# An LSTM over image rows: one write of the hidden row read by three taps, and input products for four rows at a time

### What is the reference?

```python
h = conv(x, w_i2s * mask, kernel 1x3)        # 96 -> 192 channels, left tap and masked centre
h = shuffle(h); h_rows = h.transpose(2, 0, 1, 3)
def step(carry, h_row):
    _h, c = carry
    s = conv(_h, w1, kernel 3, padding 1) + h_row     # 48 -> 192 channels, three taps
    o, f, i, g = split(sigmoid(s), 4)
    c = f * c + i * g
    _h = o * tanh(c)
    return (_h, c), _h
out_h = scan(step, h_rows)                   # 16 rows, one after another
x = x + conv(out_h, w_skip * mask_skip, 1x1) + b_skip
```

### Which lines change?

The hidden row is written once. The weights of the middle tap come in a tile of their own (two DMAs), and each gate takes three products over the hidden row. The input products are made for rows 1 to 4, 5 to 8, 9 to 12 and 13 to 15, of up to 128 columns, one pair and tap after each row of the four before; rows 1 to 4 are made ahead of row 1. Banks alternate by four rows. The skip products and VectorE's side work are placed anew.

```diff
-SKIP_ROWS = ((0, 4), (4, 8), (8, 11), (11, 15), (15, 16))
-STAT_ROWS = ((0, 11), (11, 15), (15, 16))
+SKIP_ROWS = ((0, 8), (8, 12), (12, 15), (15, 16))
+ADD_ROWS = (11, 13)
+STAT_ROWS = ((0, 12), (12, 15), (15, 16))
+        ws_mid = sb("ws_mid", [GM, NGATE, FEAT])
+        taps = (ws[:, 0, :, :], ws_mid[:], ws[:, 1, :, :])
-        REFL_PLAN = (None, None, None, (0, 3), (3, 6), (6, 8), (8, 10), (10, 12), (12, 14), (14, 16)) + (None,) * 6
+        SHORT_ROWS = (0,) + (1,) * 10 + (0,) * 5
+        IDLE_ROWS = (0,) + (3,) * 7 + (2, 3, 3, 2, 1, 2, 2, 3)
+        REFL_PLAN = (None,) * 3 + tuple((j, j + 2) for j in range(0, H, 2)) + (None,) * 5
-        def gf_bank(r): return 2 * (r % 2)
-        def io_bank(r): return 2 * (r % 2) + 1
+        CHUNK = 4
+        def gf_bank(r): return 2 * ((r - 1) // CHUNK % 2)
+        def io_bank(r): return gf_bank(r) + 1
+        def gate_cols(r, n=1): return slice((r - 1) % CHUNK * BW, ((r - 1) % CHUNK + n) * BW)
     sync:
+            for rows, source in ((slice(0, FEAT), lstm_d[G1:GM, first:middle]), (slice(FEAT, GM), lstm_d[FEAT:GM, middle:end])):
+                sp.dma_start(ws_mid[rows, :, :].rearrange("p q m -> p (q m)"), source).then_inc(ws_loaded, 16)
     tensor:
+            def input_gates(r, n, pair, tap):
+                if r > CHUNK:
+                    pe.wait_ge(o_done, r - CHUNK)
+                x = image[:, :, r:r + n, :]
+                for q in pair:
+                    if tap:
+                        last = mm(gate_out(r, q, n), wi[:, 1, q, :], x, start=True, stop=False, skip_group_check=True)
+                    else:
+                        last = mm(gate_out(r, q, n)[:, :, :, 1:W], wi[:, 0, q, :], x[:, :, :, 0:W - 1], start=False,
+                                  stop=False, skip_group_check=True)
...
+            INPUT_PARTS = [(pair, tap) for pair in ((G, F), (I, O)) for tap in (1, 0)]
             def hidden_gates(r):
                 for pair in ((G, F), (I, O)):
                     if G in pair:
-                        pe.wait_ge(hid_first, r)
                         pe.wait_ge(hid_done, r)
-                    for q in pair:
-                        mm(gate_out(r, q), ws[:, 1, q, :], hid[:, r, :, 2:W + 2], start=False, stop=False, ...)
-                    for q in pair:
-                        last = mm(gate_out(r, q), ws[:, 0, q, :], hid[:, r, :, 0:W], start=False, stop=True, ...)
+                    for tap in range(3):
+                        for q in pair:
+                            last = mm(gate_out(r, q)[:, :, 0, :], taps[tap][:, q, :], hid[:, r, :, tap:tap + W], start=False, stop=tap == 2, ...)
...
-            keep_warm(7, 11)
+            keep_warm(7, 9)
-            input_gates(0)
-            keep_warm(7, 3)
-            input_gates(1)
-            keep_warm(7, 3)
+            for pair, tap in INPUT_PARTS:
+                input_gates(0, 1, pair, tap)
+            keep_warm(7, 4)
+            for pair, tap in INPUT_PARTS:
+                input_gates(1, CHUNK, pair, tap)
+            keep_warm(7, 1)
             for r in range(1, H):
                 hidden_gates(r)
-                if r + 1 < H:
-                    input_gates(r + 1)
+                ahead = CHUNK * ((r - 1) // CHUNK + 1) + 1
+                if ahead < H:
+                    input_gates(ahead, min(CHUNK, H - ahead), *INPUT_PARTS[(r - 1) % CHUNK])
...
-                if r < 10:
-                    keep_warm(7, 4)
-                elif r < 15:
-                    keep_warm(5, 3)
-                else:
-                    keep_warm(gf_bank(14), 3)
+                keep_warm(at, IDLE_ROWS[r])
+                keep_warm(at, SHORT_ROWS[r], T)
     vector, beside the rows:
+                if r in ADD_ROWS:
+                    add_skip(ADD_ROWS.index(r))
                 if r == 11:
                     low_part(0, 0, 1)
-                    low_part(0, 1, 0)
                 if r == 13:
-                    low_part(0, 1, 1)
                     separate_sums()
+                if r == 14:
+                    low_part(0, 0, 0)            # before: in row 10, with round_b2(0)
...
-                if r == 15:
-                    low_part(0, 1, 2)
-                    split_b2(1)
-                if r == 14:
-                    dve.wait_ge(skip_add, 3)
+                if r == 15:
+                    dve.wait_ge(skip_add, 2)
                     image_stats(0, 0)
                     image_stats(0, 1).then_inc(gn_part, 1)
-                    round_b2(1)
-                    split_b2(0)
...
-                tt(hid[0:FEAT, r + 1, :, 1:W + 1], o, c_tanh, ALU.mult).then_inc(hid_first, 1)
-                if r + 1 < H:
-                    tt(hid[G1:GM, r + 1, :, 0:W], o, c_tanh, ALU.mult).then_inc(hid_done, 1)
+                tt(hid[0:FEAT, r + 1, :, 1:W + 1], o, c_tanh, ALU.mult).then_inc(hid_done, 1)
     vector, behind the rows:
             last.then_inc(gn_part, 1)            # image_stats(1, b)
+            low_part(0, 1, 0)
             add_skip(len(SKIP_ROWS) - 1)
...
             last.then_inc(gn_step, 1)            # bn_aggr
+            low_part(0, 1, 1)
             dve.wait_ge(gn_mm, 1)
...
             last.then_inc(gn_step, 1)            # gn_square
+            round_b2(0)
+            round_b2(1)
             dve.wait_ge(gn_mm, 2)
...
+            low_part(0, 1, 2)
             for b in range(B):
                 dve.wait_ge(mix_tr, b + 1)
                 norm_stats(0, b)
...
                     make_shift(l, 1)
+                    split_b2(0)
+                    split_b2(1)
                     normalise_heads(l, 0)
```

More of the change, by code:

```diff
@@ L189, in build @@
         gate = sb("gate", [128, TILES, NE])
-        lstm_first, lstm_loaded, x_loaded, const_loaded, vec_loaded = (sem(n) for n in (
-            "lstm_first", "lstm_loaded", "x_loaded", "const_loaded", "vec_loaded"))
+        lstm_first, lstm_loaded, ws_loaded, x_loaded, const_loaded, vec_loaded = (sem(n) for n in (
+            "lstm_first", "lstm_loaded", "ws_loaded", "x_loaded", "const_loaded", "vec_loaded"))
         att_loaded = [sem(f"att_loaded{l}") for l in range(LAYERS)]
@@ L196, in build @@
         hid_zeroed, idle_set, masked_w, setup = (sem(n) for n in ("hid_zeroed", "idle_set", "masked_w", "setup"))
-        gf_mm, i_mm, o_mm, gf_done, i_done, o_done, kept_done, cell_done, tanh_done, hid_first, hid_done = (sem(n) for n in (
-            "gf_mm", "i_mm", "o_mm", "gf_done", "i_done", "o_done", "kept_done", "cell_done", "tanh_done", "hid_first", "hid_done"))
+        gf_mm, i_mm, o_mm, gf_done, i_done, o_done, kept_done, cell_done, tanh_done, hid_done = (sem(n) for n in (
+            "gf_mm", "i_mm", "o_mm", "gf_done", "i_done", "o_done", "kept_done", "cell_done", "tanh_done", "hid_done"))
         skip_mm, skip_add = sem("skip_mm"), sem("skip_add")
@@ L264, in _ @@
             sp.dma_start(lstm_w[:, LSTM_FIRST:], lstm_d[:, LSTM_FIRST:]).then_inc(lstm_loaded, 16)
+            first, end = LSTM_AT["ws"]
+            middle = (first + end) // 2
+            for rows, source in ((slice(0, FEAT), lstm_d[G1:GM, first:middle]), (slice(FEAT, GM), lstm_d[FEAT:GM, middle:end])):
+                sp.dma_start(ws_mid[rows, :, :].rearrange("p q m -> p (q m)"), source).then_inc(ws_loaded, 16)
             sp.dma_start(const[:, :], const_d).then_inc(const_loaded, 16)
@@ L357, in _ @@
                 act.wait_ge(gf_mm, r + 1)
-                nc.scalar.activation(zero_gf[:, :, 1], bank[gf_bank(r)][0:GM, 0:BW], ACT.Sigmoid).then_inc(gf_done, 1)
+                nc.scalar.activation(zero_gf[:, :, 1], bank[gf_bank(r)][0:GM, gate_cols(r)], ACT.Sigmoid).then_inc(gf_done, 1)
                 act.wait_ge(i_mm, r + 1)
@@ L361, in _ @@
                     act.wait_ge(cell_done, r)
-                nc.scalar.activation(i_kept[:, :, 0], bank[io_bank(r)][0:FEAT, 0:BW], ACT.Sigmoid).then_inc(i_done, 1)
+                nc.scalar.activation(i_kept[:, :, 0], bank[io_bank(r)][0:FEAT, gate_cols(r)], ACT.Sigmoid).then_inc(i_done, 1)
                 act.wait_ge(o_mm, r + 1)
-                nc.scalar.activation(out_gate[G1:GM, :], bank[io_bank(r)][G1:GM, 0:BW], ACT.Sigmoid).then_inc(o_done, 1)
+                nc.scalar.activation(out_gate[G1:GM, :], bank[io_bank(r)][G1:GM, gate_cols(r)], ACT.Sigmoid).then_inc(o_done, 1)
                 act.wait_ge(cell_done, r + 1)
@@ L375, in _ @@
                                          ).then_inc(refl_copied, 1)
-                if r == 10:
+                if r == 12:
                     copy_image(0)
@@ L517, in _, with gate_out @@
             G, F, I, O = range(NGATE)
-            def gate_out(r, q):
+            def gate_out(r, q, n=1):
                 at = gf_bank(r) if q in (G, F) else io_bank(r)
                 rows = slice(0, FEAT) if q in (G, I) else slice(G1, GM)
[L523 to L530, removed]
-                    for q in pair:
-                        mm(gate_out(r, q), wi[:, 1, q, :], x, start=True, stop=False, skip_group_check=True)
```

(69 more changed lines are left out.)

### What did one profiled run look like?

The page is one execution under the profiler, slowest core; times in us unless marked ns, Lnnn a source line. Parts: engine busy times, 40 slices in busy tenths (PEclk is TensorE's granted clock), DMA queues, the critical chain, the costliest instruction groups (busy, mean ns, idle before and its releaser), DMA issues.

```text
span 152.0 us, 3843 instructions; the slowest of 8 cores (150.6 to 152.0 us)
## 1 busy us (share of the span) xinstructions
PE 142.6 (94%) x1509; PEld 117.9 (78%) x1509; DVE 92.9 (61%) x366; ACT 82.3 (54%) x225; POOL 19.9 (13%) x40
## 2 busy tenths in 40 slices
PE   6999899999789799999999999999999899999991
PEld 5667567778466478876789999988677678999990
DVE  3147887877778769743238857796277413853711
ACT  3033556675477375747545545856662754564541
POOL 7612000000001300001040141000000104014000
PEclk9999999999999999999999999999999999999998
DMA  5999950000000000000000000000000000000001
GB/s 142 204 299 306 335 192 0 6 0 4 0 4 2 0 0 0 4 0 4 0 0 0 4 0 2 0 4 2 0 0 4 0 0 0 4 0 0 4 0 52
DMA packets 1377, 6.01 MB, mean 40 GB/s; under 512 B 176, under 2 KB 400, under 8 KB 1104
## 3 DMA queue, kind: packets, MB, share of 16 engines
q1 hardware_dynamic: 1200, 5.54, 12.2%
q10 hardware_dynamic: 160, 0.23, 0.7%
HBM read 5.57 MB, written 0.20 MB: 38 GB/s over the span
## 4 chain that ended last, share of the span: by engine, by line
PE 73%; DVE 16%; ACT 5%; issue 3%; POOL 0%; DVEq 0%
PE psum L832 13%; PE psum L515 13%; PE psum L813 5%; PE psum L767 4%; PE psum L817 4%; PE psum L814 4%; DVE i_cell L1074 2%; PE psum L742 2%; PE psum L676 2%; PE psum L680 2%; PE psum L758 2%; ACT cell_tanh L366 2%; PE psum L706 2%; PE psum L751 2%; DVE i_kept L1071 2%
## 5 line engine op out<-in xcount | busy, mean ns | idle before, releaser
L515 PE MATMUL psum<-idle 128*128 128x512 f32 (+1 forms) x113 | 36.5, 446 | 1.2 <-DVE idle L954 1.2
L448 ACT ACTIVATE act_h<-psum,ffn_w 128x256 f32<-128x256 f32 x48 | 22.5, 473 | 18.1 <-PE psum L817 18.1
L832 PE MATMUL psum<-ffn_w,act_h 128*128 128x96 f32 x192 | 27.9, 271 | 0.0
L832 PEld LDWEIGHTS psum<-ffn_w,act_h 128*128 128x128 f32 x192 | 25.0, 191 | 0.1
L515 PEld LDWEIGHTS psum<-idle 128*128 128x128 f32 x113 | 20.7, 205 | 5.0 <-DVE idle L954 1.2
L813 PE MATMUL psum<-xh,w_high 128*128 128x256 f32 x48 | 17.3, 361 | 0.2
L817 PE MATMUL psum<-xl,w_high 128*128 128x256 f32 x48 | 13.8, 288 | 0.0
L310 POOL TENSOR_TENSOR ln_rstd<-ln_var,half_neg 128x2 f32<-128x2 f32 x8 | 5.6, 698 | 61.1 <-DVE ln_var L1136 61.0
L814 PE MATMUL psum<-xh,w_low 128*128 128x256 f32 x48 | 13.5, 280 | 0.0
L416 ACT ACTIVATE neg_high<-psum,const 112x256 fp32r<-112x256 f32 x24 | 9.8, 472 | 4.9 <-PE psum L680 4.8
L431 ACT ACTIVATE probs_T<-psum 128x384 f32<-128x384 f32 x24 | 10.1, 492 | 3.9 <-PE psum L758 3.9
(11 more groups left out here) (177 smaller groups left out, 308.6 us busy)
## 6 DMA issues: line engine op xcount, KB each, us to landing
ffn_w<-in_ffn SPq DMA_DIRECT2D x2, 1544.0 KB, 16.4
att_w<-in_att SPq DMA_DIRECT2D x2, 432.0 KB, 11.9
const<-in_const SPq DMA_DIRECT2D x1, 761.5 KB, 8.4
lstm_w<-in_lstm SPq DMA_DIRECT2D x1, 252.4 KB, 6.9
lstm_w<-in_lstm SPq DMA_DIRECT2D x1, 252.0 KB, 3.8
image<-in_x ACTq DMA_DIRECT2D x1, 192.0 KB, 4.0
out<-out_sb SPq DMA_DIRECT2D x2, 96.0 KB, 1.7
vecs<-in_vecs ACTq DMA_DIRECT2D x1, 34.0 KB, 6.7
```

The source lines that it names most:

```text
L448: nc.scalar.activation(act_h[:, b, i % 3, :], own_bank(b, HIDDEN[i % 2])[:, 0:T], ACT.Gelu, bias=part(ffn_w[l], FFN_AT, "b1")[:, i:i + 1]) ...
L515: mm(bank[at][:, 0:n], idle[:, 0:HALF], idle[:, 0:n], start=True, stop=True)
L832: last = mm(out[:, t, :], act_h[:, b, i % 3, t * HALF:(t + 1) * HALF], part(ffn_w[l], FFN_AT, "w2")[:, i * C:(i + 1) * C], start=False, st ...
```

### How fast was the old version?

| what | value |
|---|---|
| time, median of 3 | 153.68 us (153.65 to 162.05) |
| the profiled execution, its own time | 153.77 us |
| its span in the profile, slowest core | 152.0 us (cores 150.6 to 152.0) |
| granted TensorE clock, that core | 0.996 |
| TensorE busy | 142.6 us (94%) |
| VectorE busy | 92.9 us (61%) |
| ScalarE busy | 82.3 us (54%) |
| GpSimd busy | 19.9 us (13%) |
| filling products L515, in all | 36.5 us |
| chain that ended last | TensorE 73%, VectorE 16%, ScalarE 5%, issue 3% |

### What happened to the run time?

Change in run time: -2.5%.

The changed kernel takes 149.67 us, the median of four runs (149.57 to 150.54), against 153.69 us. The ratio is 0.975, 95% interval 0.971 to 0.980: 4.0 us less. (Runs in which a core was disturbed are left out of the ratios here, though not of the medians and ranges.) The profiled execution took 149.66 us, its span on the slowest core is 147.9 us (cores 146.9 to 147.9), TensorE is busy 139.8 us of it and VectorE 89.7.

What follows compares the result with a forecast made beforehand. The 16-row recurrence was taken as bound by a loop over TensorE, ScalarE and VectorE, with VectorE's side work in it. Sum: -1.1 - 1.5 + 0.7 + 1.0 = -0.9 us; forecast 152.7 us, range 151.0 to 154.3.

Steps and rivals of the forecast that it cites:

- The price of the input products: In the recurrence's rows on TensorE: two input products of 128 columns take about 0.5 us, for 0.36 of eight small ones.
- rows 2 to 11: Rows of the 16-row recurrence, put at 2.1 us each, a saving of 1.1 us.
- the start: Ahead of row 1: eight input products of 128 columns take 1.9 us; fewer fillers return part, so +0.7 us.
- strongest other side: Paired 128-column products overlap: the start costs nothing, all rows reach 1.95, 150.4 us; faster by over 2% had chance 0.11.
- The loop itself: Per row of the recurrence through TensorE, ScalarE and VectorE: 0.22 us less write, 0.09 more tap, net 0.13 us shorter.
- Rows 12 to 15: Last rows of the recurrence: weight splits leave, rows but row 12 fall to about 2.05 us, a saving of 1.5.
- Row 12: In the recurrence: it keeps its wait for the maps, while the other rows to 15 fall to about 2.05 us.
- Behind the rows: After the recurrence: VectorE gets the moved weight splits, 1.0 us more in all.
- The split of 512 columns: Last moved split on VectorE, 0.69 us long, right ahead of the token statistics: costs 0.6 us.
- The smaller splits: The other moved splits on VectorE behind the recurrence: they fit waits but for 0.4 us.
- The two splits of b2: Moved splits on VectorE behind the recurrence: they fit an idle stretch; no cost was given.

### Why was the prediction wrong?

The forecast was 152.7 us, in a range of 151.0 to 154.3, most likely within 2%. The kernel takes 149.67 us, 4.0 us less than before. (The forecast's own sum, 0.9 us off 153.68, gives 152.8.)

The step that failed is the price of the input products over four rows: a pair was put at 0.5 us and takes 0.22, as its two products run side by side on TensorE. With the same products reordered, so that the two of a row had their outputs in the same half of the partitions, the pair took 0.43 us, the rows went back to 2.12 us and the kernel to 151.17, inside the forecast range.

The main cause of the gain is the recurrence: its rows 2 to 15 take 27.97 us instead of 32.39. Several parts of the change make it up, and two that were tried alone do not pay.

- Moving VectorE's side work, with two writes and row-by-row input products kept, brings most rows from up to 2.8 us down to the loop's own 2.07, 2.2 us in all on the slowest core and 2.5 where nothing stalls. It left the kernel at 154.19 us, since most of the gain was lost behind the rows.
- Writing the hidden row once takes a further 1.8 us out of the rows (27.97 against 29.75 in the changed kernel with two writes put back, which took 152.33 us).
- That shows only where TensorE has room. With the single write and its three taps alone, TensorE held most rows, the plain ones at 2.14 us, and the kernel got slower: 156.16 us in its best run, 158.48 in the median. In the changed kernel such a row takes 1.89: 0.14 us less by the input products (0.22 for 0.36) and 0.11 less by half a filling product fewer (1.01 for 1.12). The fewer fillers were not tried by themselves.

Step by step:

- **The price of the input products.** The prediction priced the two products of 128 columns at 0.5 us, from one of 256 columns that took 0.52, as if they ran one after another. They take 0.22 us, because their outputs lie in different halves of the partitions. Hence rows 2 to 11 at 1.96 us on average and not 2.1 (2.55 us saved, not 1.1; the shorter loop below has a part in it), and the eight products ahead of row 1 in 0.98 us and not 1.9: the start cost 0.16 us, not 0.7. The prediction named this very overlap as its strongest other side and gave 150.4 us for it, with a chance of 0.11 for a gain of over 2%. A product of 96 output rows, more than a half, was the wrong row to price from. The trace before could have told: its short products, of 32 columns, already ran side by side. TensorE in three stretches of the kernel before (from and to, length, busy time with the number of matmul records under way, granted clock, DMA share, GB/s), at the input products of row 1:

```profile
8.26:8.30 0.04, 0.03 (x2) 1.00 0.44 173
8.30:8.33 0.03, 0.03 (x2) 1.00 0.00 0
8.33:8.36 0.03, 0.03 (x4) 1.00 1.05 433
```

Records came two at a time, the two of a pair within 0.01 us. In the rows a pair of 32 columns took 0.09 us and one of 128 takes 0.22: batching four rows saves, and the overlap is there at both lengths.
- Of this the Trainium skill, "TensorEngine Tiling (Array Packing)", section Tiling Modes, says that tiles of the array operate independently and can run products in parallel. The trace agrees: 2.4 us of busy time against 4.0 for the same 24 records. Its section Performance Considerations speaks of an overhead that makes a product of few columns no faster than one of about 60. The trace agrees in kind: a pair with a quarter of the columns takes 0.09 us, more than a quarter of 0.22.
- **The loop itself.** The prediction put it 0.13 us shorter: 0.22 for the write, less 0.09 for a third tap. It got 0.21 shorter: where TensorE has little else to do, in rows 10 and 15, the row takes 1.85 us, against 2.06 with two writes. The write was right (0.41 us for two, 0.20 for one in the chains), and so was the tap: from TensorE's first product over the hidden row to the sigmoid of g and f it is 0.51 us with three taps and 0.41 with two. What the sum lacked is that TensorE begins 0.05 us after the one write and 0.15 after the second of two. With two writes it waits for two semaphores, with one for one; whether that is the reason was not tested.
- **Rows 12 to 15.** Forecast 1.5 us less, measured 1.87. Row 12 keeps its 2.55 us, as forecast, since it waits for the maps through ScalarE in both kernels.
- **Behind the rows.** Forecast 1.0 us more, measured 0.55. The split of 512 columns right ahead of the token statistics was put at 0.6. It does advance the chain by 0.60, but in the kernel before VectorE waited for TensorE there, so the statistics begin only 0.44 us later (1.40 us behind the start of VectorE's operation ahead of them, `mixed`, against 0.96). The smaller splits, put at 0.4, cost about 0.15 (from the scan of row 15 to the group variance 3.82 us against 3.67), as most of them fit waits. The two splits of b2 ran in an idle stretch, as forecast: the time from the first normalised token to the first head is 17.41 us, before 17.40.

### What carries over to other kernels?

Two f32 products of 48 output rows whose outputs lie in different halves of the partitions ran side by side here, at 128 columns and at 32. Where only two stand between full-width products, take them from different halves (0.22 us for 0.43); where all eight stood together, another order cost only 0.04 us. Batch short ones (a pair of 32 columns took 0.09 us, one of 128 0.22), and price such pairs from each other, not from a product that needs both halves: whether products of a kind run side by side can be seen in the trace at hand. In a loop over several engines, shortening the loop, freeing the busiest engine and moving side work out had to come together: each of two parts that were tried alone here gave nothing or a loss. And look behind the stretch you shorten, as a wait that grew by 0.4 us there went, on five of eight cores, with a fall of the clock that cost about 1.2.

### What did the runs show of the hardware?

**Clock.** In the kernel with VectorE's side work moved alone and in the changed kernel with two writes put back, TensorE waited 1.1 and then 0.76 us for the normalised tokens. On five of eight cores in each, its granted clock then fell to 0.5, the lower of its two levels (1.2 of 2.4 GHz), for about 3 us. In the changed kernel, with waits of 1.1 and 0.38 us, it fell on none. The other three cores had the same waits and kept their clock, so the waits are not the whole condition. What made the second wait longer is open: VectorE began the second image's normalisation 0.5 us after GpSimd had ended what it waits for, and 0.1 us after it in the changed kernel.

**TensorE without work to issue.** TensorE stood idle for 0.4 to 1.5 us in rows 5 to 8 on some cores, with input products next and nothing named that it waited for: on two cores with the side work moved alone, on four with the single write alone. The changed kernel has one longer row of this kind, of 2.11 us on one core. The number of matmul records does not explain it: 1,498 and 1,629 in the two kernels that stalled, 1,509 in the kernel before, which did not, and 1,439 in the changed one. Whether instructions came too late was not tested.

**Halves and the full width.** In the changed kernel a record of the input products begins 0.10 us after the one before it in its half, but the filling product behind them, of the full width, 0.20 us after their last. Behind products of 32 columns it is 0.14 instead of 0.05. So the change from half to full width cost TensorE about 0.09 us each time (an estimate from these steps).

**GpSimd and VectorE.** On six of the eight cores of the changed kernel the scan of row 2 took 0.74 to 0.76 us instead of 0.28, on the slowest one while GpSimd's product of two tiles, begun in the same 10 ns, took 0.61. Timeline of the changed kernel, that core:

```profile
12.30 0.61 POOL L312 TENSOR_TENSOR refl_vecs<-vecs,refl_coef 32x256 f32<-32x256 f32 x1
12.30 0.76 DVE L1072 TENSOR_TENSOR_SCAN i_cell<-zero_gf,i_kept 48x64 f32<-48x64 f32 x1
```

On the other two cores the scan took 0.28 us and GpSimd's operation 0.70. With the single write alone, and with the input products in the same half, GpSimd's product began 0.20 to 0.26 us ahead of the scan on all eight cores, and the scan took 0.53 to 0.56. In every one of these 22 cases of a long scan it ended 0.15 us behind GpSimd's product. In the kernel before, where the scan began 0.10 us first, it took 0.28 and GpSimd's product 0.61. The Trainium skill, "SBUF — State Buffer", section Who interferes with whom, says that VectorE and GpSimd share a pair of ports, which one holds while the other waits. The traces agree in kind: each long scan ended only behind GpSimd's product. Where it took 0.74 to 0.76 us, in the changed kernel, row 3 took 2.30 to 2.32 us instead of 1.89, so that rows 2 to 15 took 27.95 to 27.97 us on those six cores and 27.53 on the least delayed one.
